# Weight casts of a mixture-of-experts stage moved one tile up ScalarE's order, and the second tile's split moved ahead of a fetch on GpSimd

### What does this kernel compute?

```python
def _L0_ffn_ref(x, rW1, rb1, rW2, rb2, rW3, rb3, eW1, eb1, eW2, eb2):
    capacity = int(T / E * CAPACITY_FACTOR)          # 19 slots for each expert in each batch row
    h = jax.nn.relu(x @ rW1 + rb1)
    h = jax.nn.relu(h @ rW2 + rb2)
    scales = jax.nn.softmax(h @ rW3 + rb3, axis=-1)
    topk_scales, topk_experts = jax.lax.top_k(scales, k)
    ...
    hh = jax.nn.relu(jnp.einsum('ebnc,ech->ebnh', dispatched, eW1) + eb1[:, None, None, :])
    eout = jnp.einsum('ebnh,ehc->ebnc', hh, eW2) + eb2[:, None, None, :]
    gathered = eout[e_flat, b_idx, pos_c]
    gathered = jnp.where(keep[..., None], gathered, 0.0).reshape(B, T, k, C)
    return jnp.sum(topk_scales[..., None] * gathered, axis=2)
```

### Which lines change?

On ScalarE, the cast of the next expert's first matrix now follows the activations of tile 0 (before: tile 1), and that of its second matrix those of tile 1 (before: tile 2). GpSimd's subtractions stay where they are, in tiles 1 and 2. On GpSimd, in the first expert alone, the low part of tile 1 is made in tile 0's place, ahead of the fetch of tile 2; before, it came after that fetch.

```diff
@@ gpsimd, turn
                 for q in range(2):
                     for j in range(TPE):
-                        if first and q == 0 and j == 1:
+                        if first and q == 0 and j == 0:
                             pool.wait_ge(d["first_x"], CC + 4)
-                        if not (first and q == 0 and j == 0):
-                            split_x(2 * i + q, j, q, first and q == 0 and j == 1)
+                            split_x(0, 1, 0, first=True)
+                        elif not (first and q == 0 and j == 1):
+                            split_x(2 * i + q, j, q)
                         if not (last and q == 1 and j >= TPE - 2):
                             gather(*two_after(i, q, j))
                         if j == 1 and not (last and q == 1):
@@ scalar, turn
                                 scale(*two_before(i, q, j))
                             if t == 3 and not (first and q == 0 and j == 0) and not (last and q == 1 and j == TPE - 1):
                                 x_high(*one_after(i, q, j))
+                        if j == 0 and not (last and q == 1):
+                            w1_high(2 * i + q + 1, 1 - q)
                         if j == 1 and not (last and q == 1):
-                            w1_high(2 * i + q + 1, 1 - q)
-                        if j == 2 and not (last and q == 1):
                             w2_high(2 * i + q + 1, 1 - q)
```

### What did one profiled run look like?

How to read it: one execution, slowest core, us unless ns; L and a number is a source line. 1 busy time by engine, 2 the same in 40 slices (tenths; PEclk the granted TensorE clock), 3 DMA queues, 4 the chain that set the end, 5 groups by cost and what they waited for, 6 DMA issues and landing times. The chain is left out here.

```text
span 3162.3 us, 46859 instructions
## 1 busy us (share of the span) xinstructions
PE 2976.1 (94%) x15155; PEld 2480.5 (78%) x15155; DVE 1916.9 (61%) x4331; ACT 997.7 (32%) x1709; POOL 1229.3 (39%) x1102
## 2 busy tenths in 40 slices
PE   8868899999999999999999999997999898899898
PEld 7867688888888888888888888885788787787787
DVE  6767665565655655656556556565566565566575
ACT  3664322222222222222222222232342342333332
POOL 3941222222233232222322322224557556556554
PEclk9989899999999999999999999998999999999999
DMA  4658411111111111111111111103345344354343
GB/s 134 175 151 255 171 57 52 54 60 61 40 61 60 51 57 54 60 61 41 61 60 47 56 59 60 58 30 105 92 114 125 79 113 111 75 122 114 78 104 45
DMA packets 277192, 265.91 MB, mean 84 GB/s; under 512 B 26616, under 2 KB 257234, under 8 KB 275074
## 3 DMA queue, kind: packets, MB, share of 16 engines
q1 hardware_dynamic: 243692, 209.86, 21.2%
q0 software_dynamic: 31632, 54.61, 9.1%
q10 hardware_dynamic: 1766, 0.20, 0.0%
HBM read 138.64 MB, written 125.96 MB: 84 GB/s over the span
## 5 line engine op out<-in xcount | busy, mean ns | idle before, releaser
L93 PE MATMUL ps_m<-a_hi,w_hi 128*128 128x512 f32 x2048 | 806.8, 394 | 0.0
L95 PE MATMUL ps_m<-a_hi,w_lo 128*128 128x512 f32 x2048 | 797.8, 390 | 0.0
L94 PE MATMUL ps_m<-a_lo,w_hi 128*128 128x512 f32 x2048 | 797.0, 389 | 0.0
L1128 ACT ACTIVATE relu<-ps_m,rb 128x512 f32<-128x512 f32 x512 | 352.2, 688 | 1281.3 <-PE ps_m L95 1280.6
L1074 POOL CAST a_part<-a_rest 128x512 bf16<-128x512 f32 x256 | 193.3, 755 | 1298.8 <-DVE a_rest L1273 1298.8
L1270 DVE CAST a_part<-relu 128x512 bf16<-128x512 f32 x256 | 109.3, 427 | 587.3 <-ACT relu L1128 586.5
L95 PEld LDWEIGHTS ps_m<-a_hi,w_lo 128*128 128x128 f32 x2048 | 384.5, 188 | 81.4
L93 PEld LDWEIGHTS ps_m<-a_hi,w_hi 128*128 128x128 f32 x2048 | 384.7, 188 | 79.4 <-DVE w_lo L960 0.5
L94 PEld LDWEIGHTS ps_m<-a_lo,w_hi 128*128 128x128 f32 x2048 | 384.8, 188 | 77.2
L1942 PE MATMUL ps_o<-d_w,d_a_hi 128*128 128x512 f32 x1216 | 423.5, 392 | 0.0
L1831 ACT ACTIVATE d_relu<-ps_d,d_b 128x512 f32<-128x512 f32 (+1 forms) x320 | 208.9, 664 | 614.7 <-PE ps_d L95 606.3
(11 more groups left out here) (279 smaller groups left out, 4435.3 us busy)
## 6 DMA issues: line engine op xcount, KB each, us to landing
turned_rows_scratch<-d_turned SPq DMA_DIRECT2D x40, 512.0 KB, 2.7
d_gath<-turned_rows_scratch SPq DMA_DIRECT2D x160, 128.0 KB, 3.0
w_raw<-in_L_ffn_eW SPq DMA_DIRECT2D x16, 1024.0 KB, 7.1
h_scratch<-xn SPq DMA_DIRECT2D x64, 252.0 KB
result<-c_h SPq DMA_DIRECT2D x32, 504.0 KB
x_scratch<-c_x SPq DMA_DIRECT2D x32, 504.0 KB
turned_scratch<-c_h SPq DMA_DIRECT2D x31, 512.0 KB, 2.6
xT_raw<-turned_scratch SPq DMA_DIRECT2D x124, 128.0 KB, 2.8
```

The source lines that it names most:

```text
L93: pe.matmul(out, w_hi, x_hi, start=start, stop=False)
L94: pe.matmul(out, w_hi, x_lo, start=False, stop=False)
L95: return pe.matmul(out, w_lo, x_hi, start=False, stop=stop)
L1128: act.activation(relu[:, t % RELU], ps_m[t % MM][:, 0:GW], ACT.Relu, bias=bias[:, t:t + 1]).then_inc(relu_done, 1)
```

### How long did it take before?

| What | Value |
|---|---|
| time, median of 3 runs | 3166.28 us (3166.03 to 3174.55) |
| the profiled execution's own time | 3164.04 us |
| its span in the profile | 3162.3 us |
| mean granted TensorE clock | 0.972 |
| TensorE matmul busy | 2976.1 us (94%) |
| VectorE busy | 1916.9 us (61%) |
| GpSimd busy | 1229.3 us (39%) |
| ScalarE busy | 997.7 us (32%) |

### What happened to the run time?

Faster: a run takes 3.2% less time than it did.

The changed kernel took 3068.76 us (median of 4 runs, 3063.92 to 3070.6), the kernel before 3168.72 us (4 runs, 3166.03 to 3174.55). The ratio is 0.968, 95% interval 0.966 to 0.970: 100 us gained.

A forecast was written before the change was run, and what follows sets the result against it. TensorE was taken to bound the expert stage, stopped by GpSimd's late low parts. Six experts' 87 us plus the first's 12 us gave 99 us, less a few for hidden waits: 3070 us, range 3060 to 3095.

The forecast's parts named there:

- The mechanism: Expert stage: GpSimd idles 12.37 and 10.77 us before weight subtractions until ScalarE's casts, making low parts late for TensorE.
- The price per expert: Six experts: 120.1 us each against 105.65 us undisturbed; 14.5 us apiece for waits and slower clock, 87 us gained.
- How much sooner: GpSimd's low parts: the one behind the first idle stretch some 11 us sooner, the second no later than TensorE wants it.
- ScalarE is idle where the casts now stand: ScalarE in the expert stage: each cast moves a tile earlier into idle time, 11.45 us ahead of the tile shown.
- The mis-sized term: First expert: one late tile and the second tile's 5.8 us wait go; with the clock behind them about 12 us.
- a few us for waits that the old ones might hide: Expert stage: a few us taken off the 99 us sum for waits that the old ones hid.
- The other side: Weight loads late at tile 0's end hold ScalarE: 5 us more in 7 experts, 3200 us; slower by over 0.3%: 0.02.

### Why was the prediction right, and where one term of it was not?

The prediction was 3070 us; measured were 3068.76, and 100 us gained where the forecast stood for about 96. The mechanism was right. That the number came so close is in part luck: several errors of 3 to 9 us nearly cancel, as told below.

**The main cause.** In every expert that prepares weights GpSimd stood idle for 10.2 to 12.6 us ahead of each of the next expert's two weight subtractions, until ScalarE had cast the weights behind the tile's last activation. The scatter of a tile and the low part of the next input tile stood behind that in GpSimd's program, and TensorE waited for those low parts: 13 times, 69.7 us. With only the two casts one tile sooner all 13 waits were gone and the kernel took 3079.6 us against 3169.4. With the casts left where they were, and the subtractions put one tile later (both with the small change on GpSimd), it took 3066.0 us: the gain is that GpSimd finds the casts done, whichever side is moved.

**The price per expert.** The prediction took the last expert, which prepares no weights, as what an undisturbed one costs (105.65 us), the spacing of the casts as what the others cost (120.1 us), and 6 x 14.5 = 87 us as the gain. Measured from first activation to first activation, the second to the seventh expert gained 84.2 us, and four of them now take 105.4 to 105.9 us. Two errors in the 87 us nearly cancel, which is luck. The other two experts take 112.9 and 107.1 us after the change, because of a stop that both kernels have, so 8.8 us of the excess over 105.65 could not be won. And the spacing of the casts runs through the rest of the first expert instead of that of the seventh, which made the six experts 6.1 us too short (720.8 us, where they took 726.9). The method held because it priced the slower clock together with the waits. The waits alone give 75.5 us; the other part is layer 1's matmuls, 768.3 us busy before and 741.9 after, because the granted clock was 0.50 to 0.52 right after each wait (1.2 instead of 2.4 GHz).

**How much sooner.** It said that the third tile's low part would come some 11 us sooner. In the third expert it came 11.8 us sooner, counted from the second tile's first activation. For the fourth tile it said "no later", that is, in time: it came 13.3 us sooner, counted from the third tile's first activation. It also held that ScalarE is idle where the casts now stand, but showed the idle time ahead of the fifth tile (11.45 us). At the place itself ScalarE still had 7.22 us to spare in that expert, between the first cast and the second tile's first activation.

**The mis-sized term.** The prediction gave the first expert about 12 us, for one late tile and for the second tile's wait of 5.8 us, which "the other half of the change takes away" (the half on GpSimd, where the second tile's low part is made ahead of a fetch), "with the clock behind them". The first expert gained 15.9 us. The two waits alone were 5.82 and 6.14 us, 12.0 together, so the 12 us held nothing for the clock. Behind them 13 and 8 matmuls started at the slow spacing, which cost about 4 us more (an estimate from TensorE's timeline), and that is the missing 3.9. The step was also put too simply, as if the half on GpSimd stood by itself. Alone it gained nothing that the runs can tell (3168.2 against 3169.4 us, ratio 1.000, 0.999 to 1.001): it starts the second tile sooner, so that ScalarE, within that tile, waits 7.64 us for the third tile's data; the weight cast stands behind that wait, so the third tile's low part comes only 3.5 us sooner while TensorE wants it 7.8 us sooner, and TensorE waits there. With the first cast ahead of that wait the half on GpSimd is worth 7 to 9 us (the first expert 106.8 us without it and 98.2 with it; 114.1 and 106.9 where the second cast was not moved). In the full change ScalarE still waits 7.65 us for that data, and its last four activations of the second tile begin only at 2230.36 us. TensorE does not stop for that: the four results stay in its four result buffers while it runs layer 2 of the first tile, from 2226.27 us on. The errors again nearly cancel: 2.8 us too much in six experts, 3.9 us too little in the first. Last, the prediction took off a few us for waits that the old ones might hide; none came up, and without that term it would have said about 3067.

**The other side.** The way to a slower kernel, weights that have not landed when ScalarE comes to the earlier cast, did not happen: no wait of ScalarE for them is in the trace of the changed kernel.

### What carries over to other kernels?

Where an engine that walks its program in order waits for a side job of another, look at what stands behind the wait, not at how long the engine idles: with the first cast alone moved one tile sooner GpSimd waited 119.5 us for the second, 44 us more than before, and TensorE paid nothing for the increase. Price the removal of such waits by a stretch of the same trace that has none of them, since the clock after a wait is part of the price (about a quarter here, 26.4 of 100 us), and check that the stretches compared hold the same tiles and the same stops. Removing an early wait can be worth nothing until the next thing in the chain is moved, so try the halves of a change both apart and together.

### What did the runs show of the hardware that was not expected?

VectorE's casts and subtractions of activations stood still while GpSimd subtracted. In the kernel after, GpSimd's subtraction of the first matrix runs from 2427.91 to 2432.56 us. VectorE's timeline beside it:

```profile
2428.66 4.20 DVE L1861 CAST d_a_hi<-d_relu 128x512 fp32r<-128x512 f32 x1 [1.27 <-ACT d_relu L1832]
...
2434.71 0.42 DVE L1861 CAST d_a_hi<-d_relu 128x512 fp32r<-128x512 f32 x1
```

The same cast takes 0.42 us undisturbed; here it ended at 2432.86 us, 0.30 us after GpSimd's subtraction. A subtraction of VectorE beside the fourth tile's low part took 4.17 instead of 0.69 us: it ran from 2460.14 to 2464.31 us, GpSimd's pair from 2460.66 to 2463.75 us.

Not all of VectorE's work was held back. In the kernel before, its additions of layer 2's results, which read one operand from PSUM, took their usual 0.42 us in the midst of GpSimd's subtraction (2463.01 to 2467.68 us), while a conversion of 19 columns took 3.60 us beside the next one (2491.19 to 2495.86 us), against 0.23 us each in the kernel after:

```profile
2463.32 0.42 DVE L1884 TENSOR_TENSOR d_out<-ps_o,d_b 128x256 f32<-128x256 f32 x1 [1.00 <-PE ps_o L1944]
2463.78 0.42 DVE L1886 TENSOR_TENSOR d_out<-ps_o,d_out 128x256 f32<-128x256 f32 x1
2466.03 0.42 DVE L1884 TENSOR_TENSOR d_out<-ps_o,d_b 128x256 f32<-128x256 f32 x1 [1.83 <-PE ps_o L1944]
...
2492.30 3.60 DVE L1871 TENSOR_SCALAR d_row_at<-d_meta,first_row 128x19 int32<-128x19 f32 x1 [1.64 <-POOLq L1748]
```

The Trainium skill, page "SBUF — State Buffer", section "SBUF: two separate sides", says that VectorE and GpSimd share a port pair that is locked for a whole instruction, and that the other engine blocks fully; on VectorE's side it names instructions in a fast two-port mode or with two inputs in SBUF. The trace agrees with the blocking, and the additions, with one input in SBUF, ran free. Why the subtraction of 4.17 us is recorded from 0.52 us ahead of GpSimd's pair to 0.56 us behind it is not shown.

So the new order moved GpSimd's first weight subtraction and the low parts behind both of them into layer 1's time, when VectorE splits activations. VectorE's casts of activations went from 198.5 to 250.9 us busy and its subtractions from 223.6 to 246.0 us, 74.8 us in all; the small conversions went from 27.6 to 1.8 us, which is why VectorE as a whole is busy only 45.0 us more. No wait of TensorE for VectorE in the stage grew from it.
